# A rewritten prologue, a reordered weight stream, and attention scores issued one key tile at a time

### Which function is being tuned?

```
x  = x + attn(layernorm(x))            # x: 16 x 2048 x 1024, float32
    xn = layernorm(x); q = ln(xn @ Wq); k, v = split(xn @ Wkv); k = ln(k)   # 16 heads, 4 groups, d = 64
    attn = softmax(q k^T / 8) v; return attn @ Wout
x  = x + ffn(layernorm(x))
    s = mean(abs(w)); wq = clip(round(w / s), -1, 1) * s                    # w1: 4096x1024, w2: 1024x4096
    bitlinear(x, w) = quant_act(x) @ wq^T
    h = gelu(bitlinear(x, w1)); return bitlinear(h, w2)
```

### What does the change do?

Prologue: the jobs of one block of x are no longer done step after step. Loads of x go out before Wkv, the K and Q work of different blocks is interleaved by hand, and only 6 of the 74 weight jobs are done there; the other 68 are spread over the same 100 rounds. K's scratch (KH) gets a buffer of its own in place of Q's, and two waits that this needed are gone.

Weight stream: w2 is summed before w1, so that the last six chunks of w1 still lie in the buffers when it is made ternary; those six are not loaded again. ScalarE sums 13 chunks and VectorE 19, where each had 16.

Rounds: S and PV alternate by one key tile instead of two, with the other work split between the halves.

```
+def by_act(m, r):
+    return r % 2 == 1 and (m == 1 or r < 10)
+def chunk(j):
+    return 10 + j if j < 6 else j - 6
...
-        if 2 <= i < 54:
-            put("sp", "SG", i + 4)
+        if 6 <= i < 37 or 43 <= i < 53:
+            put("sp", "SG", i + 5)
...
     put("pool", "ONES", 0)
     x_in(0)
     put("sp", "CONST", 0)
-    put("sp", "SG", 0)
-    put("sp", "SG", 1)
     x_norm(0)
     put("dve", "BND", 0)
     put("act", "BNA", 0)
-    put("dve", "BNE", 0)
+    x_in(1)
+    put("sp", "SG", 0)
+    put("sp", "SG", 1)
+    for j in range(4):
+        xt(0, j)
+    x_norm(1)
     weights(0)
     weights(1)
-    x_in(1)
...
-    for T in range(4):
-        for h in (0, 1):
-            q(T, h)
-        if T > 1:
-            qt(T - 2)
-        for i in range(3):
-            weights(6 + 3 * T + i)
+    xt(3, 0)
+    q(0, 0)
+    xt(3, 1)
+    q(0, 1)
+    tick()
...
-    stream = 18
+    stream = 6
...
-            while stream < min(74, 18 + (56 * (64 * p + k)) // (64 + FIRST)):
+            while stream < min(74, 6 + (68 * (64 * p + k)) // (64 + FIRST)):
...
-            if p < NB:
-                i = 128 * p + 2 * k
-                for kt2 in (i, i + 1):
-                    put("pe", "S", kt2)
-                    put("act", "EXP", kt2)
-            ... other work until mid
-            ... PV of the two tiles before, then other work until granted
+            for half in (0, 1):
+                i = 128 * p + 2 * k + half
+                if p < NB:
+                    put("pe", "S", i)
+                    put("act", "EXP", i)
+                goal = granted if half else mid
+                while pos < len(jobs) and jobs[pos][1] and (half and last or spent + jobs[pos][0] / 2 < goal):
+                    cost, fn, *args = jobs[pos]
+                    fn(*args)
+                    spent += cost
+                    pos += 1
+                i -= 2
+                if i >= 0 and (p < NB or p == NB and k == 0):
+                    put("pe", "PV", i)
...
-    KH = QH[:, 0].rearrange("p (t w) -> p t w", w=256)
+    KH = XC.bitcast(BF16)[:, 1024:2048].rearrange("p (t w) -> p t w", w=256)
```

More of the change, by code:

```diff
@@ L21 @@
 TABLES = "natural_log_exp_and_others"
-SLOTS = {"SG": 6, "SH": 4, "LK": 8, "LX": 4, "LAO": 2, "OUT": 4}
+SLOTS = {"SG": 6, "SH": 4, "LK": 8, "LX": 4, "LAO": 2, "OUT": 4, "SPL": 4}
 DMA = ("CONST", "SG", "SH", "LK", "LX", "LAO", "AOS", "OUT", "SPL", "LXT", "WRO", "WRQ", "WQS", "WOS")
@@ L77, in make_plan, with lk, bn, x_in @@
     put, at = pl.put, pl.at
-    def x_in(b):
+    def lk(b):
         for T in range(4 * b, 4 * b + 4):
             put("sp", "LK", T)
+    def bn(b):
+        for T in range(4 * b, 4 * b + 4):
             put("dve", "BN", T)
+    def x_in(b):
+        lk(b)
+        bn(b)
+    def tick():
+        pl.now += 1
+        pl.flush()
+    def x_norm(b):
         put("act", "RX", b)
@@ L86, in x_in @@
             put("dve", "NM", b)
-    def x_norm(b):
         for T in range(4 * b, 4 * b + 4):
@@ L203, in sg_user @@
         if i < 42:
-            return ("act" if i % 2 else "dve", "WA" if i % 2 else "WD", (i - 10) // 16, (i - 10) % 16)
+            m, r = 1 - (i - 10) // 16, (i - 10) % 16
+            return ("act", "WA", m, r) if by_act(m, r) else ("dve", "WD", m, r)
         return ("dve", "WT", 0, i - 42)
@@ L236, in make_plan @@
     put("act", "BNA", 0)
-    put("dve", "BNE", 0)
+    x_in(1)
[4 more added lines that the diff above has]
+    x_norm(1)
     weights(0)
     weights(1)
-    x_in(1)
[L241 to L257, removed]
-    for T in range(4):
-        for h in (0, 1):
-            q(T, h)
-        if T > 1:
-            qt(T - 2)
-        for i in range(3):
-            weights(6 + 3 * T + i)
-    qt(2)
+    x_in(2)
+    put("dve", "BNE", 0)
+    put("sp", "SG", 2)
+    put("sp", "SG", 3)
+    for j in range(4):
+        xt(1, j)
+    lk(3)
+    put("sp", "SG", 4)
+    put("sp", "SG", 5)
+    put("sp", "SG", 6)
+    put("sp", "SG", 7)
+    for T in range(4):
+        kv(T)
+    x_norm(2)
+    k_hat(0)
+    weights(2)
+    kv(4)
+    kv(5)
+    kt(0)
+    kv(6)
+    kv(7)
+    bn(3)
+    for j in range(4):
+        xt(2, j)
+    weights(3)
+    x_norm(3)
+    k_hat(1)
+    weights(4)
+    weights(5)
+    kv(8)
+    kv(9)
+    kt(1)
+    kv(10)
+    kv(11)
+    put("sp", "SG", 8)
+    put("sp", "SG", 9)
+    put("sp", "SG", 10)
+    xt(3, 0)
[3 more added lines that the diff above has]
+    tick()
+    xt(3, 2)
+    q(1, 0)
+    tick()
+    xt(3, 3)
+    k_hat(2)
+    tick()
+    q(1, 1)
+    tick()
+    kv(12)
+    qt(0)
+    kv(13)
+    tick()
+    kt(2)
+    q(2, 0)
+    kv(14)
+    tick()
+    q(2, 1)
+    kv(15)
+    tick()
+    qt(1)
+    k_hat(3)
+    tick()
+    q(3, 0)
+    tick()
+    q(3, 1)
+    tick()
+    qt(2)
+    kt(3)
+    lk(4)
+    tick()
+    tick()
+    tick()
     qt(3)
-    stream = 18
+    bn(4)
+    stream = 6
     for p in range(NB + 1):
@@ L336, in make_plan @@
             last = k == 63
-            if p < NB:
-                i = 128 * p + 2 * k
-                for kt2 in (i, i + 1):
-                    put("pe", "S", kt2)
-                    put("act", "EXP", kt2)
[L342 to L359, removed]
+            for half in (0, 1):
[12 more added lines that the diff above has]
+                    put("pe", "PV", i)
+                    if i % 16 == 15:
+                        put("dve", "NRM", i // 16)
+                    if i % 128 == 127:
+                        put("sp", "AOS", i // 128)
         assert pos == len(jobs)
@@ L527, in _ @@
                     sp.wait_ge("WOC", i - 12)
-                elif 16 <= i < 48:
-                    sp.wait_ge("WA" if i % 2 else "WD", (i - 16) // 16, (i - 16) % 16)
+                elif 16 <= i < 42:
+                    m, r = 1 - (i - 16) // 16, (i - 16) % 16
+                    sp.wait_ge("WA" if by_act(m, r) else "WD", m, r)
                 elif i >= 48:
@@ L535, in _ @@
                                 ).then_inc(sems[f"SG{i % 6}"], 16)
-                elif i < 10 or 26 <= i < 42:
-                    w_in, r = (wq_in, i - 2) if i < 6 else (wout_in, i - 6) if i < 10 else (w2t_in, i - 26)
+                elif i < 26:
+                    w_in, r = (wq_in, i - 2) if i < 6 else (wout_in, i - 6) if i < 10 else (w2t_in, i - 10)
                     q.dma_start(out=slot.rearrange("p (c w) -> p c w", w=1024),
@@ L541, in _ @@
                 else:
-                    r = (i - 10) % 16
+                    r = i - 26 if i < 42 else chunk(i - 42)
                     q.dma_start(out=slot, in_=w1t_in[128 * (r // 2):128 * (r // 2) + 128,
@@ L562, in _ @@
                 if T >= 8:
-                    sp.wait_ge("XN", T - 8)
+                    sp.wait_ge("XN", T // 4 * 4 - 5)
                 q.dma_start(out=XK[T % 8], in_=x_in[128 * T:128 * T + 128]).then_inc(sems[f"LK{T % 8}"], 16)
@@ L586, in _ @@
                 sp.wait_ge("XTE", b, 3)
-                q.dma_start(out=scr_x[b], in_=(None, HT, Pf, HT, XSb, HT, XSb, HT)[b]).then_inc(sems["SPL"], 16)
+                q.dma_start(out=scr_x[b], in_=(None, HT, Pf, HT, XSb, HT, XSb, HT)[b]).then_inc(sems[f"SPL{b % 4}"], 16)
             elif kind == "LXT":
@@ L782, in _ @@
                 free("WS", m)
-                pe.wait_ge("WA", m, 15)
-                pe.wait_ge("WD", m, 14)
+                pe.wait_ge("WA", m, 15 if m else 9)
+                pe.wait_ge("WD", m, 14 if m else 15)
                 o = bank(F32, "WS", m)
@@ L890, in _ @@
                 m, r = ix
-                act.wait_ge("SG", 10 + 16 * m + r)
+                act.wait_ge("SG", 26 - 16 * m + r)
                 act.wait_ge("ONES", 0)
-                w = SG[(10 + 16 * m + r) % 6]
+                w = SG[(26 - 16 * m + r) % 6]
                 q.activation(out=w, in_=w, func=AF.Abs,
@@ L927, in _ @@
                     pool.wait_ge("KT", b - 1)
-                if t == 0 and b == 4:
-                    pool.wait_ge("QT", 3)
                 k = b % 2 * 16 + 4 * t
@@ L1069, in _ @@
                     dve.wait_ge("QT", T - 2)
-                if T < 8:
-                    dve.wait_ge("KT", 4 * (T // 4) + 3)
                 q.tensor_tensor(out=QH[:, T % 2].rearrange("p (g d) -> p g d", d=64),
@@ L1215, in _ @@
                 m, r = ix
-                dve.wait_ge("SG", 10 + 16 * m + r)
+                dve.wait_ge("SG", 26 - 16 * m + r)
                 dve.wait_ge("ONES", 0)
-                q.tensor_reduce(out=wsum[:, 16 * m + r:16 * m + r + 1], in_=SG[(10 + 16 * m + r) % 6], axis=AX.X,
+                q.tensor_reduce(out=wsum[:, 16 * m + r:16 * m + r + 1], in_=SG[(26 - 16 * m + r) % 6], axis=AX.X,
                                 op=OP.add, apply_absolute_value=True).then_inc(sems["WD"], 1)
@@ L1224, in _ @@
                 if m == 0:
-                    dve.wait_ge("SG", 42 + r)
+                    if r >= 6:
+                        dve.wait_ge("SG", 42 + r)
                     dve.wait_ge("WOS", 0)
@@ L1228, in _ @@
```

(1 more changed line is left out.)

### What did one profiled run look like?

The page is one execution under the profiler, slowest core; times in us unless marked ns, Lnnn a source line. Parts: engine busy times, 40 slices in busy tenths (PEclk is TensorE's granted clock), DMA queues, the critical chain, the costliest instruction groups (busy, mean ns, idle before and its releaser), DMA issues.

```text
span 2417.1 us, 45563 instructions; the slowest of 8 cores (2404.2 to 2417.1 us)
## 1 busy us (share of the span) xinstructions
PE 2001.9 (83%) x17732; PEld 995.9 (41%) x17732; DVE 1276.7 (53%) x1758; ACT 1413.0 (58%) x1432; POOL 119.4 (5%) x109
## 2 busy tenths in 40 slices
PE   2536667667888999899998999899989999998888
PEld 1213333333444444444444444444444444444344
DVE  5346438884546455454445544545454445446563
ACT  4516776665666576656665666566666667751120
POOL 1410011000000000000000000100010000000000
PEclk9768888788999999999999999999999999999999
DMA  8396654460011101110111011111100010010100
GB/s 282 118 291 220 219 189 167 175 226 19 1 41 71 62 23 41 71 62 23 40 71 62 23 40 71 40 45 40 71 36 28 32 52 25 23 40 23 44 10 27
DMA packets 41090, 189.85 MB, mean 79 GB/s; under 512 B 4400, under 2 KB 4656, under 8 KB 32304
## 3 DMA queue, kind: packets, MB, share of 16 engines
q1 hardware_dynamic: 40880, 186.93, 23.0%
HBM read 150.22 MB, written 36.70 MB: 77 GB/s over the span
## 4 chain that ended last, share of the span: by engine, by line
PE 66%; DVE 14%; issue 9%; ACT 4%; DMA 3%; POOL 1%; SPq 1%; DVEq 0%; ACTq 0%; POOLq 0%
PE PA L776 19%; PE PA L756 16%; PE PS L642 9%; PE PV L658 9%; PE PA L737 5%; PE PA L709 3%; ACT P L811 3%; PE PA L682 2%; DVE HT L1169 2%; PE PA L765 2%; DVE QH L1072 1%; DVE s_tmp L1155 1%; DVE W L1235 1%; DMA W<-w1t 1%; DMA X<-x 1%
## 5 line engine op out<-in xcount | busy, mean ns | idle before, releaser
L811 ACT ACTIVATE P<-PS,s_nbnd 128x1024 bf16<-128x1024 f32 x1024 | 1078.7, 1113 | 513.5 <-PE PS L642 511.6
L756 PE MATMUL PA<-W,YB 128*128 128x512 fp8e4 x2048 | 487.9, 384 | 20.3 <-DVE H L1143 19.1
L776 PE MATMUL PA<-W,HT 128*128 128x512 fp8e4 x2048 | 476.7, 381 | 24.4 <-DVE HT L1169 24.4
L642 PE MATMUL PS<-QB,K 64*128 64x512 bf16 x2048 | 342.4, 397 | 104.8 <-ACT P L811 101.6
L658 PEld LDWEIGHTS PV<-V,P 128*128 128x128 bf16 x8192 | 315.5, 100 | 186.5 <-issue 127.3
L658 PE MATMUL PV<-V,P 128*128 128x65 bf16 x8192 | 351.6, 198 | 40.8 <-DVE AO L967 40.8
L1143 DVE TENSOR_SCALAR H<-PA,s_c 128x512 f32<-128x512 f32 x256 | 190.4, 749 | 319.5 <-PE PA L756 319.4
L756 PEld LDWEIGHTS PA<-W,YB 128*128 128x128 bf16 x2048 | 185.5, 99 | 270.7 <-issue 84.6
L776 PEld LDWEIGHTS PA<-W,HT 128*128 128x128 bf16 x2048 | 187.2, 98 | 260.8 <-issue 65.1
L1175 DVE SCALAR_TENSOR_TENSOR X<-PA,s_c,X 128x512 f32<-128x512 f32 x64 | 48.0, 749 | 302.4 <-PE PA L776 302.4
L642 PEld LDWEIGHTS PS<-QB,K 64*128 64x128 bf16 x2048 | 71.2, 95 | 258.5 <-issue 243.4
(11 more groups left out here) (126 smaller groups left out, 1439.6 us busy)
## 6 DMA issues: line engine op xcount, KB each, us to landing
X<-x SPq DMA_DIRECT2D x48, 512.0 KB, 4.3
W<-w1t SPq DMA_DIRECT2D x22, 1024.0 KB, 6.4
y<-X SPq DMA_DIRECT2D x32, 512.0 KB, 2.6
H<-w2t SPq DMA_DIRECT2D x14, 1024.0 KB, 6.2
WR<-scr_wo SPq DMA_DIRECT2D x6, 2048.0 KB, 7.9
H<-w1t SPq DMA_DIRECT2D x10, 1024.0 KB, 20.1
W<-w2t SPq DMA_DIRECT2D x10, 1024.0 KB, 7.6
WR<-scr_wq SPq DMA_DIRECT2D x5, 2048.0 KB, 8.0
```

What stands on the lines that cost most here:

```text
L642: ins = q.matmul(out=PS[:, i % 2, 512 * r:512 * r + 512], lhsT=K[64 * r:64 * r + 64, s, pr, 128 * kt:128 * kt + 128], rhs=QBc[p % 2][64 * ...
L756: ins = q.matmul(out=o, lhsT=YT[:, c], rhs=W1[:, c, 512 * n:512 * n + 512], start=(c == 0), stop=(c == 7))
L776: ins = q.matmul(out=o, lhsT=HTc[:, c], rhs=W2[:, c, 512 * h:512 * h + 512], start=(c == 0), stop=(c == 31))
L811: q.activation(out=P[:, i % 4], in_=PS[:, i % 2], func=AF.Exp, bias=nbnd[:, 0:1], scale=0.125).then_inc(sems["EXP"], 1)
```

### How long did it take before?

| what | value |
|---|---|
| time, median of 3 runs | 2418.17 us (2417.5 to 2422.34) |
| the profiled execution's own time | 2418.64 us |
| its span on the slowest core (7) | 2417.1 us; all cores 2404.2 to 2417.1 |
| TensorE matmul busy | 2001.9 us, 83% |
| VectorE busy | 1276.7 us, 53% |
| ScalarE busy | 1413.0 us, 58% |
| first S on TensorE | at 182.2 us |
| TensorE idle before an S, released by EXP | 101.6 us, 136 times; from 600 to 2200 us 26.4 us, 45 times |
| TensorE busy from 1100 to 1300 us | 182.12 of 200 us |

### Did it help?

Slower: a run takes 3.2% more time than it did.

The changed kernel takes 2494.53 us (median of 10 runs) where the kernel before, run beside it, takes 2417.99 us: a ratio of 1.0323, with a 95% interval of 1.0302 to 1.0344. It is slower by about 77 us. Some executions of every program here fall into a slower state at a lower granted clock; medians are over all executions, ratios and intervals over the others alone. The profiled execution took 2494.12 us; its span on the slowest core (4) is 2492.6 us.

The account below looks back on a forecast made before the run. The prediction took the prologue as bound by transfers at its end and TensorE as 91% busy in phases 2 to 7. Its terms, -55 +15 -35 +61 = -14 us, gave 2404 us, range 2355 to 2456 us.

Parts of the forecast that it names:

- -55 us: Prologue: first S at about 127 us instead of 182; two waits give 40 us, closed gaps an estimated 15 more.
- +15: Phases 0 and 1: 12 weight jobs come back, and VectorE makes weights ternary in fewer rounds; plus 15 us.
- -35: Phases 0 and 1 and later: alternating by one tile gives score buffers more time to come free; minus 35 us.
- +61: Phases 2 to 7: two single S tiles are 0.16 us dearer than a pair, over 384 rounds 61 us.
- The strongest other side: Phases 2 to 7: S and PV splits cost 96 us, EXP waits don't shrink, about 2474 us; chance of slower 0.38.

### Why was the prediction wrong?

The forecast was 2404 us, a little faster; the kernel took 2494.5, slower by 3.2%. The forecast summed four terms: -55 us for a shorter prologue, +15 for the weight work moved into the first two phases, -35 for waits of the scores for the exponentials, and +61 for single S tiles on TensorE.

**The main cause of the measured outcome is that the rounds were issued one key tile at a time, and what this costs is above all the single tiles of the scores**, in phases 2 to 7, where TensorE is over 90% busy. With only the rounds put back to pairs the changed kernel took 2425.3 us, and with only the rounds changed the old kernel took 2496.6. A round with the same matmuls and no wait inside takes 3.07 us instead of 2.86. With PV alone split such a round still takes 2.86 us; with the scores alone split it takes 3.07. Against rounds in pairs, TensorE's busy time in these phases grew by 50.6 us with the scores alone split, by 6.0 with PV alone split and by 70.0 with both.

**The +61 us were right in mechanism, and near in size partly by luck.** The forecast priced two single S tiles at 0.16 us more than a pair, read from the way out of a lone tile. The traces show 0.18 to 0.20 us for each further group of S, about half of it on the way in, which the forecast didn't price. Phases 2 to 7 together grew by 62.2 us, from 1488.7 to 1550.9, but this is net: about 70 us of TensorE's own time, less the waits that shrank there.

**The step that failed first: that a lead at the first S is a lead at the end.** The first S came at 139.7 us, 42.5 earlier, not 55. But the first two phases, for which the moved weight work was put at 15 us more, took 58.1 us more, and nothing of the lead was left. Most of this isn't the rounds' doing: with rounds in pairs the first phase was still 40.1 us longer than before (293.9 against 253.8) and the second 11.4 longer, and the kernel as a whole couldn't be told from the old one (ratio 1.0013, interval 0.9994 to 1.0032). The first phase isn't bound by its rounds alone but also by the work that runs beside them, and by the plan 42 of the weight jobs lie in it instead of 35. With 12 chunks of the weight sums cut to a corner, the phase shrank by 20.1 us, to 273.8. VectorE was then busy 142.2 us in it and ScalarE 172.6, about as before the change (145.8 and 171.5; 154.5 and 182.0 with the rounds in pairs), so about half of the loss is this work. Issuing two loads of x earlier shortened it by 5.0 us, though the chain had shown a wait of 21.6 us there. The other 15 us stay open. The traces name two candidates that no run tried apart. One is an order: ScalarE's reciprocal root of the variance, for the layer norm of the second sequence, now stands directly ahead of its use instead of one block earlier, and TensorE's wait for that normalisation in this phase grew from 4.5 to 25.2 us; the two edits left it as it was. The other is TensorE's granted clock, 0.82 on average before and 0.77 with the rounds in pairs: the same 1676 recorded matmuls were busy 172.9 us instead of 165.8. The 11.4 us of the second phase weren't tested either. VectorE's work of making the weights ternary now lies in fewer rounds: from 400 to 540 us it is busy 129 of 140 us in the changed kernel instead of 116, and with the rounds in pairs PV waits 13.2 us for VectorE in this phase instead of 7.0.

**The second step that failed: -35 us of waits.** The idle time of TensorE ahead of S did shrink, by 48.6 us over the span, more than forecast. But the same reordering raised the idle time ahead of PV, which waits for VectorE's normalisation of the output, from 40.8 to 80.1 us, so that 9 us net were won. With the rounds alone changed in the old kernel it was 74.4 us, so this too is the split. The forecast looked at one buffer that alternates (the scores) and not at the other (the accumulator of PV). In the changed order the last PV of a query group is followed by one S and half a round's work, and then the next group's first PV, which must wait for VectorE to empty the accumulator; before, nearly a whole round's work lay between. With PV alone split this wait grew by 34.5 us from 680 to 2150 us, against rounds in pairs.

**The strongest other side was named, and its size came near.** It was put at 0.25 us a round for the split and 2474 us in all, or 2455 with half of the waits gone. The measured price of a round without waits is 0.21 us (3.07 - 2.86), between this and the forecast's 0.16. The measured 2494.5 lies above even 2474, since the prologue was still credited with 55 us against 15.

Sum of what was measured, between the two profiles: -42.5 + 39.1 + 19.0 + 62.2 - 2.4 = 75.4 us; the spans differ by 75.5. The forecast's sum was -14, so it missed by 89.5: 12.5 us at the first S, 43.1 in the first two phases, the 35 of the waits, which these lengths already hold, 1.2 in phases 2 to 7, less 2.4 at the end.

### What carries over to other kernels?

Where TensorE is the bound, count the groups of matmuls that use half of the rows in a round, not only the matmuls: put these side by side, and split such a group only where it ends a wait that costs more than the extra way in and out. Before work is moved out of a prologue, read what bounds the stage that takes it, and count a lead only at that stage's end. A small job that moves closer to its use can make engines behind it wait, as the layer norm's root seems to here. A new alternation order has to be checked for every buffer that it shares, here the scores and the accumulator of PV.

### What did the runs show of the hardware?

Going into and out of the S matmuls, which use 64 of the 128 rows, costs TensorE time that no wait shows. In the changed kernel, the weight loads around them (start, length, instructions, idle before):

```profile
1373.05 0.10 PEld L712 LDWEIGHTS PS<-QB,K 64*128 64x128 bf16 x2
1373.37 0.30 PEld L728 LDWEIGHTS PV<-V,P 128*128 128x128 bf16 x8 [0.23 <-issue]
...
1374.05 1.41 PEld L826 LDWEIGHTS PA<-W,YB 128*128 128x128 bf16 x8 [0.23 <-issue]
1375.57 0.49 PEld L728 LDWEIGHTS PV<-V,P 128*128 128x128 bf16 x8
```

From a feed-forward matmul to PV, the weight load runs ahead: it starts at 1375.57 us and the first PV matmul at 1375.79. From S to the feed-forward it doesn't: load and matmul both start at 1374.05, after 0.23 us in which the load unit stood idle. Going in costs as well: 8 feed-forward matmuls take 1.83 us from their start when an S follows (1356.61 to 1358.44 with the scores alone split) and 1.74 when a PV follows (1374.05 to 1375.79), so 0.09 us on the way in. A lone S tile holds TensorE 0.32 us until the next start and a pair 0.54, so the second tile adds 0.22 and the way out is 0.10 us. The two sides together, 0.19 us, fit the 0.18 to 0.20 us measured per group. That the half rows are the reason, and not something else in S, is argued: no run gave S another shape.

The Trainium skill, TensorEngine Tiling (Array Packing), under Key Properties, says: "Changing tiling mode (not just tile) drains the TensorE". The trace agrees where 64-row and 128-row matmuls alternate; the page gives no price, and here a group, with its way in and out, cost 0.18 to 0.20 us. Between PV and the feed-forward, both of 128 rows, the trace shows no such cost: with PV alone split the round stayed at 2.86 us.
